# One hand-written order of 185 stages, and landing buffers for the next image's rows, in a two-layer gated cross-attention kernel

### Which function is being tuned?

```python
x = x + tanh(g_xattn[0]) * attn0(layernorm(x), ctx)      # 16 heads of 16, scaled scores, softmax, output product
x = x + tanh(g_ffn[0])   * fft_ffn(layernorm(x))         # one 256x256 product, made from the sparse spectrum
x = x + tanh(g_xattn[1]) * attn1(layernorm(x), ctx)      # the same attention with a relative position bias
x = x + tanh(g_ffn[1])   * moe(layernorm(x))             # 8 experts, top 2 by a sigmoid gate, relu squared
```

### What does the change do?

Each engine's part of a stage is now a stage with a name of its own (for one transposition PE's `turn` and ACT's `turned`; for a row product PE's `rows_by`, DVE's `add_x`, DVE's `stats`, POOL's `rstd`, DVE's `norm`), so each queue has an order of its own, and a step of one engine may stand in the pass after that in which the engine before it did its part. `by_key` is split: its last 16 products are the stage `less_max`. `spread` is split from `spread_rest`. The halves, slots and the counting are gone. One function, `one_pass(run, t, n, first)`, lists the 185 stages for this pair t and the next pair n; the same list is run once with n alone before the loop, 15 times in it, and once with t alone behind it. Stage by stage, in short (s is the step 0 to 3 in the image's chain, `n:` marks the next pair, every fifth carries its number):

The buffers and the waits on them, cut to the core:

```diff
-        x_end = sb1("x_end", [P, NC, D])
+        x_new = [sb1(f"x_new{u}", [P, NC, D]) for u in range(2)]
+        xs = [sb1(f"xs{u}", [P, NC, D]) for u in range(2)]
+        x_end = [sb1(f"x_end{u}", [P, NC, D]) for u in range(2)]
...
+        turned_s = [sb1(f"turned_s{u}", [P, NK, T]) for u in range(2)]
...
-            def load_x(u, t):
-                wait(sp, f"var_ready{u}", num(t, 4, 0))
-                sp.dma_start(x[u][:], a["x_rows"][bass.ds(num(t, 2 * T, u * T), T), :]
+            def load_x(t, u):
+                wait(sp, f"xs_ready{u}", num(t, 1, 0))
+                wait(sp, f"x_biased{u}", num(t, 2, -1))
+                sp.dma_start(x_new[u][:], a["x_rows"][bass.ds(num(t, 2 * T, u * T), T), :]
...
+            def bias_x(t, s, u):
+                if s == 0:
+                    pool.wait_ge(sem(f"x_in{u}"), num(t, 16, 16))
+                    wait(pool, f"added{u}", num(t, 3, 0))
+                else:
+                    pool.wait_ge(sem(f"xn_ready{u}"), num(t, 3, 1))
+                pool.tensor_tensor(x[u][:], (x_new, x)[s][u][:], (bo_row, ffn_row)[s][:, None, :].to_broadcast([P, NC, D]), ALU.add)\
+                    .then_inc(sem(f"x_biased{u}"), 1)
...
+            def norm_start(t, u):
+                dve.wait_ge(sem(f"rstd0_ready{u}"), num(t, 1, 1))
+                wait(dve, f"turned_s{u}", num(t, 1, 0))
+                for c in range(NC):
+                    last = dve.tensor_scalar(xs[u][:, c], x_new[u][:, c], mv0[u][:, c, 0:1], rstd0[u][:, c:c + 1], ALU.subtract, ALU.mult)
...
-                hold("scores", "scores_read", "scores")
+                hold("scores", f"mx_ready{u}", t, 2 * G, l * G + g + 1)
...
+            def less_max(t, u, l):
+                pe.wait_ge(sem(f"neg_mx_ready{u}"), num(t, 2, l + 1))
...
-            do["tables"]()
-            first_half(start)
-            second_half(start)
-            do["bias"]()
...
+            one_pass(run, None, (0, 0), (0, 0))
             with fori(0, PAIRS - 1) as it:
...
+                one_pass(run, (it, 0), (it, 1), None)
...
+            one_pass(run, (PAIRS - 1, 0), None, None)
```

More of the change, by code:

```diff
@@ L261, in wait @@
                 engine.wait_ge(sem(name), value)
-        def since(t, per, value):
-            return value if isinstance(t[0], int) else t[0] * per + value
-        made = {}
         held = {}
[L272 to L333, removed]
-        def part1_order(do, fori):
[L337 to L347, removed]
-            held.clear()
[L349 to L379, removed]
-            do["tables"]()
-            first_half(start)
-            second_half(start)
-            do["bias"]()
-            with fori(0, PAIRS - 1) as it:
[L385 to L410, removed]
@@ L656, in _ @@
             pool.wait_ge(sem("consts"), 13)
-            part1_order({
-                "stats0": lambda u, t: pow_var(0, u, t), "output": lambda l, u, t: pow_var(2 * l + 1, u, t),
-                "ffn": lambda u, t: pow_var(2, u, t), "norm": norm, "spread": spread, "weights": weights, "send": send,
-            }, pool.Fori)
+            part1_order({"rstd": rstd_of, "bias_x": bias_x, "spread": spread, "spread_rest": spread_rest, "weights": weights, "send": send}, pool.Fori)
             pool.wait_ge(sem("ends_ready"), 1)
@@ L940, in _ @@
             part1_order({
[L941 to L943 removed]
+                "bias": bias, "keys_lo": keys_lo, "stats": stats_of, "norm_start": norm_start, "norm": norm, "add_x": add_x,
+                "value_rows": value_rows, "queries_lo": queries_lo, "maxima": maxima, "divide": divide, "choose": choose,
+                "columns": columns, "places": places,
             }, loop)
@@ L1088, in rows_by, with queries, by_query @@
                 last.then_inc(sem(f"o_done{u}"), 1)
[L1089 to L1099 removed]
+                hold("B", f"added{u}", t, 3, s + 1)
+            def queries(t, u, l):
+                if l == 0:
+                    pe.wait_ge(sem(f"s_ready{u}"), num(t, 1, 1))
+                else:
+                    pe.wait_ge(sem(f"t_ready{u}"), num(t, len(TURNS), TURNS.index("t2") + 1))
+                clear("B")
                 for g in range(G):
                     part = slice(g * P, (g + 1) * P)
[L1102 removed]
+                    last = product(bankB[:, g * T:(g + 1) * T], [(w[:, WQ[l], k, part], (turned_s, turned_x)[l][u][:, k]) for k in range(NK)])
                 last.then_inc(sem(f"q_done{u}"), 1)
[L1104 to L1106 removed]
+                hold("B", f"q_lo_ready{u}", t, 2, l + 1)
+            def by_query(t, u, l, g):
                 if g == 0:
```

491 lines of the change are left out of this document (350 added, 141 removed).

### What does the profiler show before the change?

How to read it: one execution, slowest core, us unless ns; L and a number is a source line. 1 busy time by engine, 2 the same in 40 slices (tenths; PEclk the granted TensorE clock), 3 DMA queues, 4 the chain that set the end, 5 groups by cost and what they waited for, 6 DMA issues and landing times.

```text
span 2479.7 us, 42311 instructions
## 1 busy us (share of the span) xinstructions
PE 1927.1 (78%) x13746; PEld 1605.5 (65%) x13747; DVE 1047.0 (42%) x2925; ACT 719.0 (29%) x1401; POOL 746.0 (30%) x1021
## 2 busy tenths in 40 slices
PE   4777777877777777877777777878770899999998
PEld 3666566656666666666666665666650688888887
DVE  2344444444444444344443444343434444444443
ACT  1222222122222222222222222222212455554554
POOL 2122322231323223231313223222313244444444
PEclk8889888988888898988888898889885899999999
DMA  2200101010100101010100101010105444444443
GB/s 83 47 27 16 33 17 25 19 31 11 31 19 22 30 16 28 17 31 13 31 19 22 28 14 33 17 25 19 28 15 169 85 70 71 72 70 71 71 70 49
DMA packets 172668, 96.99 MB, mean 39 GB/s; under 512 B 103200, under 2 KB 165792, under 8 KB 172640
## 3 DMA queue, kind: packets, MB, share of 16 engines
q1 hardware_dynamic: 144896, 58.52, 9.7%
q0 software_dynamic: 27744, 38.10, 8.9%
HBM read 44.77 MB, written 46.76 MB: 37 GB/s over the span
## 4 chain that ended last, share of the span: by engine, by line
PE 58%; issue 19%; DVE 10%; ACT 6%; POOL 4%; DMA 2%; SPq 0%; DVEq 0%; POOLq 0%; ACTq 0%
PE bank L1013 25%; PE scores L1013 9%; PE scores L1187 5%; PE bank L1074 3%; PE bank L1187 2%; ACT turned_x L713 2%; PE scores L1141 2%; DVE mx L877 2%; PE scores L1147 2%; POOL x L603 2%; PE scores L1246 2%; PE bank L1246 1%; POOL rstd L597 1%; DVE stats L831 1%; PE scores L1229 1%
## 5 line engine op out<-in xcount | busy, mean ns | idle before, releaser
L597 POOL TENSOR_TENSOR rstd<-var,half_power 128x2 f32<-128x2 f32 x128 | 90.1, 704 | 906.6 <-DVE var L837 906.6
L680 POOL DMA_INDIRECT out<-y,ids x144 | 224.5, 1559 | 356.3 <-DMA out<-y,ids 199.0
L1013 PE MATMUL bank<-w,turned_x 128*128 128x256 f32 x768 | 236.2, 461 | 85.7 <-ACT turned_x L713 85.7
L1013 PEld LDWEIGHTS bank<-w,turned_x 128*128 128x128 f32 x768 | 168.7, 231 | 131.8 <-issue 72.0
L997 DVE SCALAR_TENSOR_TENSOR h<-scores,relu 128x512 f32<-128x512 f32 x144 | 99.6, 692 | 292.2 <-ACT relu L768 244.2
L1129 PE MATMUL scores<-ident,mx 128*128 128x128 f32 x128 | 42.9, 437 | 206.7 <-DVE mx L877 206.7
L713 ACT ACTIVATE turned_x<-bank 128x512 f32<-128x512 f32 x192 | 114.7, 597 | 278.0 <-PE bank L1074 276.8
L855 DVE TENSOR_TENSOR x<-x,bank 128x512 f32<-128x512 f32 x64 | 44.0, 688 | 335.5 <-PE bank L1013 335.5
L877 DVE TENSOR_REDUCE mx<-scores 128x16 f32<-128x1232 f32 x128 | 183.9, 1436 | 4.1 <-PE scores L1120 2.4
L730 ACT ACTIVATE pr<-scores 128x1024 f32<-128x1024 f32 x128 | 124.2, 1022 | 190.5 <-PE scores L1153 190.5
L1013 PE MATMUL bank<-down_hi,ht_hi 128*128 x576 | 174.5, 303 | 0.3 <-issue 0.3
(11 more groups left out here) (200 smaller groups left out, 4525.5 us busy)
## 6 DMA issues: line engine op xcount, KB each, us to landing
xe<-sorted_rows SPq DMA_DIRECT2D x72, 257.0 KB
x<-x_rows SPq DMA_DIRECT2D x32, 256.0 KB, 2.9
out<-x_end SPq DMA_DIRECT2D x32, 256.0 KB, 3.0
raw<-w_up_t SPq DMA_DIRECT2D x8, 512.0 KB, 4.8
raw<-w_down_t SPq DMA_DIRECT2D x8, 512.0 KB, 4.8
ctx<-ctx_t SPq DMA_DIRECT2D x32, 77.0 KB, 2.0
vb<-v_rows SPq DMA_DIRECT2D x64, 38.5 KB
out<-y,ids POOLq DMA_INDIRECT x144
```

The lines of the kernel that those rows point to most:

```text
L597: pool.tensor_tensor(rstd[u][:], var[u][:], half_power[:], ALU.pow).then_inc(sem(f"rstd_ready{u}"), 1)
L680: pool.indirect_dma_start(out=acc, out_offset=bass.IndirectOffsetOnAxis(ap=ids[j][:], axis=0), in_=y[j][:], in_offset=None, compute_op=ALU ...
L1013: last = pe.matmul(dst, w_, m, start=n == 0, stop=n == len(pairs) - 1)
```

### How long did it take before?

| | us |
|---|---|
| median of 3 runs | 2460.46 |
| the profiled execution, its own time | 2481.56 |
| its span, first to last instruction | 2479.7 |
| busy within the span: PE / weight loads / DVE / ACT / POOL | 1927.1 / 1605.5 / 1047.0 / 719.0 / 746.0 |
| mean granted TensorE clock | 0.878 |

### What was predicted before the run?

Latency between engines and low clock bound the kernel: a 112.6 us pass falls to 70 work + 11 waits + 6 clock = 87 us, saving 384 us, plus 14 behind the loop: 2062 us off the median, range 1985 to 2225 us.

### Faster or slower?

The edit saved 19.1% of the run time.

The changed kernel takes **1991.18 us** (median of 4 runs, 1988.95 to 1993.66) beside 2460.39 us of the kernel before (median of 4): a ratio of 0.8095, 95% interval 0.8081 to 0.8109, or 469 us less. Its profiled execution took 1992.05 us with a span of 1990.2 us.

What follows compares the result with a forecast made beforehand.

Steps and rivals of the forecast that it cites:

- the 13.2 us become about 0.1 us: PE's four waits per loop pass before turn_max for the second group's maximum: 13.2 us now, about 0.1 us after.
- the walk: New queues followed through one steady pass with the trace's durations: PE's waits total 10.7 us, taken as 11, for 26.7 us.
- half of the 31.5 us, 16 us, is lost: Loop pass: 31.5 us run at 1.2 GHz instead of 2.4, costing 16 us and leaving 70 us of PE work.
- Low stretches are nearly all work: Loop pass: the low-clock time holds almost no waiting, as the waits lie ahead of it; basis for the 16 us loss.
- On the line between the two that is 0.93 ... 6 us: New pass's clock, from idle shares of old loop and part 2: 13% idle gives 0.93, 6 us lost.
- The loop's forecast of 87 us: One new pass: 70 + 11 + 6 = 87 us, 25.6 us less than 112.6; 384 us over 15 passes.
- I take no change, within 8 us: The 103.5 us before the loop (set-up, table loads, first layer alone) were to stay as they are, within 8 us.
- Behind the loop: The last pair's second layer, 63.1 us, scaled by 87 / 112.6 to 49 us: 14 us less.
- places 9 and 58: PE queue places where rows come late for a layernorm: waits of 0.4 us and 0.9 us, plus at most 1.5 us contention.
- Every us of delay is one us: POOL's send(1) ends 0.6 us before rstd(1,1)'s statistics; if that cover goes, each us delays PE one us before place 9.
- the second rival: The waits move: some hand-over, likeliest send(1) before rstd(1,1), comes a few us late; 102 us a pass, 2295 us, chance 0.07.
- Cost and gain nothing: Loading the next image's rows into x_new: no time cost or gain, only freedom of place for steps such as stats(0,0).

Runs made afterwards that it cites:

- The fillers: Kernel before with 16 small unused bf16 products ahead of PE's wait before each turn_max: 2405.3 us, ratio 0.9784.
- the one execution of 2126.2 us: Changed kernel without landing buffers, next image's first steps moved behind the load: 2126.2 us once, 2195.0 to 2197.9 us three times; changed kernel beside it 1991.5 us.

### Why was the prediction right, and where it was off?

**The waits: right in place, with two sizes that cancel.** The step "the 13.2 us become about 0.1 us" came out at 0, and the walk's waits lie at the places named. The walk had `rstd(1,1)` 0.6 us behind the end of `send(1)`, the trace has 0.5. In sum the walk gave 10.7 us and the trace counts 6.9 us idle, because the walk took the end of the matmul ahead for waiting; PE's work was put at 70 us and is 73.5 us in the pass at full clock, where those ends count as busy. Work and waits together are 80.4 us, forecast were 81. That this sum agrees to 1% is partly luck: the 70 us came from a price of the clock that was too high by about as much.

**The clock: mis-sized twice.** The step "half of the 31.5 us, 16 us, is lost" failed first. PE's busy time in a pass was 85.9 us and is 73.5 us at full clock, so at most 12.4 us were lost. That is half of 25 us, so some 7 of the 31.5 us at the lower level were waiting, which "Low stretches are nearly all work" had put at nothing. (The slow product read beside it stood behind 0.76 us of waiting for `turned_x` on PE; the 1.00 us is the idle time of the weight loads.) Two other rows agree. The fillers gave back 4.2 us a pass for a rise of the loop's clock from 0.87 to 0.92; by the same rate, as an estimate, the rise from there to the full clock is worth 7 us more. And the loop of before takes 1667.5 us at 0.87 and 1689.4 us at 0.86, with PE idle for 26.8 and 26.7 us a pass and busy for 84.4 and 85.9 us: this is where the 21 us between the profiled execution and the median lie.

"On the line between the two that is 0.93 ... 6 us" failed second: the clock is 0.98, and the loss 75.1 - 73.5 = 1.6 us a pass. The line between the loop of before and part 2 did not hold; with no wait above 1.1 us the clock was almost untouched, though the thin places exist. The loop's forecast of 87 us came out at 82.0, 75 us in 15 passes, and 66 us of these are this term. With 15 us of the start and 1.5 us behind the loop that makes the 92 us by which the profiled execution is below its forecast of 2084 us; against the median's 2062 us it is 71 us, since 469 us and not 489.5 are to be explained there.

The rule of the Trainium skill that was set against the change (TensorE: Matmul & The Clock Gate, "A second HAM failure mode: psum-queue depth-cycling") gives no length for its micro-idles. Here 12 waits of 0.2 to 1.1 us in the pass shown went with a granted clock of 1.00 in it and 0.98 in the loop, so in this kernel they did not bring the oscillation that it describes.

**The start: missed.** "I take no change, within 8 us" failed: the stretch became 15.2 us shorter. I had looked at the end of this stretch, the bias copies, and not at its beginning, where POOL's `rstd` stood behind four spreads (3 us by experiment) and the clock was at 0.83.

**Behind the loop: right.** 15.5 us against 14.

**DVE beside POOL: little on PE's path.** Up to 1.5 us were allowed for it at places 9 and 58. DVE's busy time rose by 2.1 us a pass, but PE's waits at the two places are 0.7 us together, where the walk had 1.3; at most a few tenths of them can be this.

**`send(1)`: right as a cover, wrong as a price.** "Every us of delay is one us" is too little: 1.4 us of work, which moved `rstd(1,1)` from 0.5 to 1.65 us behind the end of the send, cost 2.5 us a pass. And the second rival, in which something in POOL's queue comes a few us late, was a real danger: in the kernel with the send one place later it happened, at 4 us a pass.

**The landing buffers: their worth was mis-sized.** "Cost and gain nothing", with freedom of place as the only use, took the freedom as small. In this order it is worth 9 us a pass, going by the one execution of 2126.2 us.

### What carries over to other kernels?

When one engine waits in every hand-over and none is near its bound, give each engine its own order and walk the queues with the durations of the trace: here the walk found the waits of a pass before anything was built, all but one to about 0.3 us. A single step moved in a shared order proves little, since the wait comes back at the next thing in the same queue; look for what is queued behind the step that you move, and behind those that wait for it. The clock came as a second dividend here, up to 10.8 of the 30.6 us a pass; to price it, take PE's busy time in a pass at full clock from that of now, and not half of the low-clock time.

### What did the runs show that was not expected?

- The same loop took 1689.4 us at a granted clock of 0.86 in the kernel before and 1667.5 us at 0.87 in the one that differs only ahead of the loop, with PE idle for the same time and only its busy time changed.
- Sixteen useless products of 128 columns before each of 64 waits made the old kernel 2.2% faster.
- The normalized rows for the router (`xr`) went from a median of 405 ns each to 624 ns, 702 ns within the loop, where POOL works beside them. It cost nothing, as PE's products never wait for them in the loop.
